# A layer kernel on eight cores: five large loads moved behind the second chunk's keys, three of them cut into slices of 2 KB

## Chip, cores, metric

One Trainium2 chip, a program on all 8 cores. Each core works on 4 of the 32 sequences and holds all the weights; the cores exchange nothing. The metric is the time of one execution in device microseconds, which is that of the slowest core.

## Reference

The input `x` has 32 sequences of 256 tokens with 256 channels, float32; `cond_8` gives 8 weights for each sequence. With the helper functions left out:

```python
y = einsum('btc,oc->bto', x, W_base) + b_base + 2 * einsum('bter,eor,be->bto', einsum('btc,erc->bter', x, As), Bs, cond)
q, k, v = (silu(short_conv(y @ W.T, conv)) for W, conv in ...)   # 4 taps, 16 heads of 16
q, k = l2norm(q), l2norm(k)
beta = sigmoid(y @ Wb.T)
for t in tokens:                                    # delta rule, state S of 16 x 16 for a head
    v_new = (v[t] - k[t] @ S) * beta[t]
    S = S + outer(k[t], v_new)
    o[t] = (q[t] / 4) @ S
x = x + (o * rsqrt(mean(o * o) + eps) * o_norm_w) @ Wo.T
w_bot = einsum('bg,got->bot', cond, weight * mask)  # a map of 256 x 256 for each sequence
z = einsum('bnt,bot->bno', x, w_bot) + bias
h = square(relu(einsum('bsd,fd->bsf', z, W_fc)))    # 1024 hidden
drive = einsum('bsf,df->bsd', h, W_proj)
out = x + (spikes of 5 steps of a leaky neuron driven by drive) / 5
```

## The kernel before

A core's tokens are handled in four chunks of 64 tokens (for all 4 sequences), each chunk in four steps of 16 tokens for the recurrence (16 steps in all), and the feed-forward in eight windows of 32 tokens. The order of the work is written out by hand, one list for each engine: `PE_ORDER` (TensorE), `ACT_ORDER` (ScalarE), `DVE_ORDER` (VectorE) and `POOL_ORDER` (GpSimd). An entry such as `yb 2@2` is one step, for chunk 2, in PSUM bank 2 of a ring of five. An engine carries out its list strictly in order; each step waits at its head on semaphores of other engines. SyncE has no list but a queue of DMAs.

The steps that matter here:

- `yb c` (line 824) multiplies chunk c by `WbaseT`, eight matmuls of 128x256; `yl c` (line 833) adds the low-rank part. `k0`, `k1`, `v0`, `v1`, `q0`, `q1` (line 849) project to keys, values and queries. `gram`, `k_tok`, `v_tok`, `score` and `qn` (line 875) are groups of 64 short matmuls each.
- `kpair c` on ScalarE (line 667; `kfirst` for chunk 0) applies silu to the convolved keys of chunk c and writes `k_pair`. It raises `kpair_ready` to c + 1.
- On GpSimd, `length c` (line 356) is a power, `inv0` to `inv3` eliminate a triangular system of the chunk, `root w` (line 378) is a reciprocal root for window w, `mask 0` multiplies the map by its mask, and `output 0` (line 371) scales `WoT` by the norm's weights. `POOL_ORDER` has `length 1, output 0, inv0 1, inv1 1, inv2 1, inv3 1, root 0, mask 0`.
- `output 0` begins with `pool.wait_ge(late_loaded, 48)`. The semaphore gets 16 from each of the loads of `WoT`, `WfcT` and `WprojT`, so the step needs all three, though it reads only `WoT`.
- `turn 1` on VectorE (line 471) turns the inverse of chunk 1, which `solve 4` on TensorE needs. `normal 0` on VectorE (line 559) uses `root 0`; TensorE's `oT 0` and then `x2 0` follow it.
- `map j` on TensorE (line 1002) builds the map from `region` (the map's weights) and waits for `map_loaded` to be 32, that is for `region` and `maskT`. `fc0`, `fc1` (line 1032) and `drive` (line 1044) are the feed-forward.

The weights come in with these DMAs, in this order: from ScalarE `AsT`, `WbaseT`, `BsT`, `WbetaT`; from SyncE the first chunk of `x`, `col`, the key weights and constants, then after `base_loaded` the second chunk, the value and query weights, constants, chunks 3 and 4, and then five large loads: `region` (2048 KB, 16 KB for a partition), `maskT` (256 KB, 2 KB), `WoT` (256 KB, 2 KB), `WfcT` (1024 KB, 8 KB) and `WprojT` (1024 KB, 8 KB). Nothing keeps these five back. Behind them on SyncE's queue are only the eight stores of the output, one for each window.

Of the kernel before, what the change touches and what calls it, by code (L numbers as in the profile page):

```python
# [12 lines left out]
P = 128  # L13
# [63 lines left out]
    root 6"""  # L77


def pieces(plan):  # L80

    out = []
    for piece in plan.replace("\n", " ").split(","):
        name, _, bank = piece.strip().partition("@")
        kind, number = name.split()
        out.append((kind, int(number), int(bank) if bank else None))
    return out
# [25 lines left out]

def build(nc, x, consts, columns, w_as, w_bs, w_base, w_qkv, w_beta, w_o, w_map, mask_map, w_fc, w_proj, out):
    NW, _, CB, B, _ = out.shape
    T = NW * WIN
    C = CB * P
    F = w_fc.shape[2]
    FB = F // P
    D = RANK  # L120
    PAIRS = C // (2 * D)
# [8 lines left out]
    assert B * 2 * STEP == P and LANES == 32 and Q * 32 == P and NW * WIN == T  # L130

    PE_PLAN, ACT_PLAN, DVE_PLAN, POOL_PLAN = map(pieces, (PE_ORDER, ACT_ORDER, DVE_ORDER, POOL_ORDER))

    with ExitStack() as ctx:
        def sb(name, shape):
            return ctx.enter_context(nc.sbuf_tensor(name, shape, F32))
# [19 lines left out]
        WoT = sb("WoT", [P, 2, C])  # L156
        WfcT = sb("WfcT", [P, CB, F])
        WprojT = sb("WprojT", [P, FB, C])
# [4 lines left out]
        region = sb("region", [P, OG * C])  # L163
        map_w = region[:, :].rearrange("p (g t) -> p g t", g=OG)
# [39 lines left out]
        state = sb("state", [P, 2, CB * B, Q * D])  # L204
# [56 lines left out]
        def rows_of(b):  # L261
            return slice(b * 32, (b + 1) * 32)
# [50 lines left out]
        @block.sync  # L313
        def _(sp):
            sp.dma_start(xT[:, 0, :, :, :], x[:, 0, :, :, :]).then_inc(x_loaded[0], 16)
            sp.dma_start(col[:, :], columns).then_inc(col_loaded, 16)
            sp.dma_start(WqkvT[:, 0, :, :], w_qkv[:, 0, :, :]).then_inc(weight_loaded["k"], 16)
            sp.dma_start(cst[:, 0:FIRST_CONST], consts[:, 0:FIRST_CONST]).then_inc(const_loaded, 16)
            sp.wait_ge(base_loaded, 16)
            sp.dma_start(xT[:, 1, :, :, :], x[:, 1, :, :, :]).then_inc(x_loaded[1], 16)  # L320
            sp.dma_start(WqkvT[:, 1, :, :], w_qkv[:, 1, :, :]).then_inc(weight_loaded["v"], 16)
            sp.dma_start(WqkvT[:, 2, :, :], w_qkv[:, 2, :, :]).then_inc(weight_loaded["q"], 16)
            sp.dma_start(cst[:, FIRST_CONST:], consts[:, FIRST_CONST:]).then_inc(triangle_loaded, 16)
            sp.dma_start(xT[:, 2, :, :, :], x[:, 2, :, :, :]).then_inc(x_loaded[2], 16)
            sp.dma_start(xT[:, 3, :, :, :], x[:, 3, :, :, :]).then_inc(x_loaded[3], 16)
            sp.dma_start(map_w, w_map).then_inc(map_loaded, 16)
            sp.dma_start(maskT[:, :, :], mask_map).then_inc(map_loaded, 16)
            sp.dma_start(WoT[:, :, :], w_o).then_inc(late_loaded, 16)
            sp.dma_start(WfcT[:, :, :], w_fc).then_inc(late_loaded, 16)
            sp.dma_start(WprojT[:, :, :], w_proj).then_inc(late_loaded, 16)  # L330
            for g in range(NW):
                sp.wait_ge(out_ready, g + 1)
                sp.dma_start(out[g].rearrange("p a b t -> p (a b t)"), out_sb[:, g % 2, :]).then_inc(out_stored[g % 2], 16)
            for r in range(2):
                sp.wait_ge(out_stored[r], 16 * (NW // 2))

        @block.gpsimd
        def _(pool):
# [20 lines left out]
            def mask_map_rows(_):  # L359
                pool.wait_ge(map_loaded, 32)  # L360
                for a in range(CB):
                    for j in range(2):
                        evicted(pool, ("map", 2 * a + j))
                    last = pool.tensor_tensor(
                        mapT[:, a, :, :], mapT[:, a, :, :],
                        maskT[:, a, :].rearrange("p (u o) -> p u o", u=1).broadcast_to([P, B, C]), ALU.mult)
                last.then_inc(map_ready, 1)

            def scale_output(_):
                pool.wait_ge(late_loaded, 48)  # L370
                pool.tensor_scalar(WoT[:, :, :], WoT[:, :, :], normcol, 1.0, ALU.mult, ALU.mult).then_inc(wo_ready, 1)
# [427 lines left out]
        def _(pe):  # L799
# [66 lines left out]
            def place(a, b, i):  # L866
                return (a * B + b) * SC + i
# [79 lines left out]
            def answer_state(s):  # L947
                c = s // SC
                if s % SC == 0 or s == 1:
                    pe.wait_ge(qpar_ready, c + 1)  # L950
                if s % 2 == 0 and s:
                    pe.wait_ge(ocopy_ready, s // 2)
                pe.wait_ge(state_ready, s)
                for a in range(CB):
                    for b in range(B):
                        at = (s % 2) * P + a * 64
                        last = pe.matmul(banks[rows_of(b), ANSWER, at:at + 64], q_par[:, c % 2, place(a, b, s % SC), :, :],
                                         state[:, s % 2, a * B + b, :], start=(a == 0), stop=False, skip_group_check=True)
                last.then_inc(from_state, 1)

            def answer_own(s):
# [75 lines left out]
            def drives(g, j):  # L1037
# [8 lines left out]
                if j:  # L1046
                    filled(name, last)

            STEPS = {"h": rank_sums, "yb": base, "yl": lora, "beta": project_beta, "gram": grams,
                     "k_tok": key_tokens, "v_tok": value_tokens, "score": score, "qn": query_sums, "ks": from_keys,  # L1050
                     "solve": solve, "add": add_state, "qs": answer_state, "own": answer_own, "oT": answer_channels,
                     "x2": after_attention, "map": map_rows, "z_tok": z_tokens, "z": z_channels,
                     "fc0": lambda g: hidden(g, 0, 0), "fc0b": lambda g: hidden(g, 0, 1), "fc1": lambda g: hidden(g, 1, 0),
# [88 lines left out]
```

## Time and profile before

| | |
|---|---|
| median of 3 runs | 221.86 us (207.49, 221.86, 223.32) |
| profiled execution | 209.33 us |
| its span, slowest core | 206.8 us |
| spans of all cores | 199.7 to 206.8 us |
| TensorE busy in the slowest core | 192.8 us, 5140 matmuls and 5140 weight loads |
| VectorE, ScalarE, GpSimd busy | 117.3, 103.2, 108.2 us |
| DMA | 9.18 MB, 44 GB/s over the span |

The span goes from the first to the last instruction of a core. In the tables and rows PE is TensorE, PEld its weight loads, DVE VectorE, ACT ScalarE, POOL GpSimd and SP SyncE; SPq is SyncE's queue of DMAs. L824 is line 824 of the kernel before. "Issue" as a releaser means that the engine waited for nothing that the profile shows. The granted clock (PEclk) is in parts of 2.4 GHz.

### The profile page before, as it was taken

To read this page: it belongs to the slowest core of one execution; us is meant where nothing else is said; L and a number is where in the kernel's file an instruction comes from. 1 tells how busy PE (TensorE), PEld (TensorE's weight loads), DVE (VectorE), ACT (ScalarE), POOL (GpSimd) and SP (SyncE) were. 2 spreads that over 40 slices of the span, in tenths; PEclk is the share of its full clock that TensorE was granted. 3 is DMA by queue.
4 is the path that set the end of the run, shared out by engine and by line. 5 is a ranking of instruction groups with operands and counts; after the bars stand their busy time and mean duration, and the time that the engine had idled before them with its cause. 6 is when DMAs were issued, how large, how long until landed. Compare 5 with 4: busy or idle time off the path is not lost.

```text
span 206.6 us, 11313 instructions; the slowest of 8 cores (199.7 to 206.8 us)
## 1 busy us (share of the span) xinstructions
PE 192.8 (93%) x5140; PEld 164.0 (79%) x5140; DVE 117.3 (57%) x262; ACT 103.2 (50%) x203; POOL 108.2 (52%) x154
## 2 busy tenths in 40 slices
PE   7779997999899999899999999999999999999990
PEld 2557774777787879687988888889889999898990
DVE  0147793399995756984348643489333736250534
ACT  2049598497969279855517432233532232364240
POOL 8100399889888743998895799875031050000000
PEclk9999996999999999999999999999999999999999
DMA  4699970000000000000000000000000000000010
GB/s 117 170 205 322 330 295 8 5 3 5 3 3 6 3 3 6 3 6 3 3 8 30 3 6 3 3 32 3 29 3 6 29 3 8 29 0 3 0 51 25
DMA packets 3934, 9.18 MB, mean 44 GB/s; under 512 B 688, under 2 KB 2224, under 8 KB 3504
## 3 DMA queue, kind: packets, MB, share of 16 engines
q1 hardware_dynamic: 3312, 7.88, 12.7%
q8 instruction: 40, 0.66, 1.4%
q10 hardware_dynamic: 576, 0.59, 0.9%
q14 instruction: 6, 0.05, 0.1%
HBM read 7.42 MB, written 1.05 MB: 41 GB/s over the span
## 4 chain that ended last, share of the span: by engine, by line
PE 82%; DMA 7%; DVE 6%; issue 2%; SPq 1%; ACT 0%; ACTq 0%
PE banks L1032 15%; PE banks L1044 15%; PE banks L875 8%; PE banks L849 7%; PE banks L971 5%; PE banks L927 5%; DMA xT<-x 4%; PE banks L990 4%; PE banks L1013 4%; PE banks L1002 4%; DVE acc L423 3%; DMA WbaseT<-w_base 3%; PE banks L942 3%; PE banks L910 2%; PE banks L824 2%
## 5 line engine op out<-in xcount | busy, mean ns | idle before, releaser
L423 DVE SCALAR_TENSOR_TENSOR acc<-banks,col,acc 128x256 f32<-128x256 f32 x72 | 34.2, 482 | 9.8 <-ACT acc L628 8.1
L1032 PE MATMUL banks<-zT,WfcT 128*128 128x128 f32 x256 | 32.9, 279 | 0.3 <-issue 0.3
L378 POOL TENSOR_TENSOR o_root<-o_var,cst 128x16 f32<-128x16 f32 x7 | 20.3, 2901 | 24.1 <-DVE o_var L539 12.7
L1044 PE MATMUL banks<-hid,WprojT 128*128 128x128 f32 x256 | 32.2, 279 | 0.0
L1032 PEld LDWEIGHTS banks<-zT,WfcT 128*128 128x128 f32 x256 | 30.1, 192 | 1.1 <-issue 0.4
L1044 PEld LDWEIGHTS banks<-hid,WprojT 128*128 128x128 f32 x256 | 29.7, 192 | 1.0 <-issue 0.4
L849 PE MATMUL banks<-yT,WqkvT 128*128 128x268 f32 x96 | 26.2, 405 | 1.3 <-ACT yT L616 0.9
L772 ACT ACTIVATE hid<-banks 128x512 f32<-128x512 f32 x16 | 9.5, 596 | 27.0 <-PE banks L1032 27.0
L297 POOL TENSOR_TENSOR lower<-lower,low_tmp 128x28 f32<-128x28 f32 (+6 forms) x56 | 20.5, 366 | 4.4
L356 POOL TENSOR_TENSOR length<-key_ss,cst 128x32 f32<-128x32 f32 x4 | 21.7, 5424 | 0.1
L295 POOL TENSOR_TENSOR low_tmp<-lower 128x28 f32<-128x28 f32 (+6 forms) x56 | 19.1, 342 | 4.2
L849 PEld LDWEIGHTS banks<-yT,WqkvT 128*128 128x128 f32 x96 | 16.7, 188 | 5.8 <-ACT yT L616 1.3
L517 DVE TENSOR_TENSOR u_wide<-banks,cst 128x512 f32<-128x512 f32 x16 | 11.0, 687 | 14.2 <-PE banks L927 14.2
L526 DVE TENSOR_TENSOR state<-banks,cst 128x512 f32<-128x512 f32 x15 | 10.3, 689 | 11.5 <-PE banks L942 11.5
L628 ACT ACTIVATE acc<-banks,col 128x256 f32<-128x256 f32 x24 | 11.1, 474 | 7.6 <-PE banks L849 7.3
L288 POOL TENSOR_TENSOR lower<-grams,gamma 128x512 f32<-128x512 f32 x4 | 4.2, 1058 | 19.9 <-DVE gamma L459 19.9
L581 DVE SCALAR_TENSOR_TENSOR counts<-drive,counts 128x256 f32<-128x256 f32 x28 | 12.1, 433 | 1.0
L971 PE MATMUL banks<-u_wide,scores 32*32 32x16 f32 x1024 | 12.1, 180 | 0.1
L971 PEld LDWEIGHTS banks<-u_wide,scores 32*32 32x32 f32 x1024 | 10.3, 105 | 1.7 <-issue 0.2
L927 PEld LDWEIGHTS banks<-resid,inv_tok 32*32 32x32 f32 x960 | 9.6, 105 | 2.5 <-issue 1.0
L927 PE MATMUL banks<-resid,inv_tok 32*32 32x16 f32 x960 | 11.2, 180 | 0.1
L687 ACT ACTIVATE q_pair<-acc 32x512 f32<-32x512 f32 x16 | 10.0, 628 | 1.8 <-DVE acc L423 1.6
(99 smaller groups left out, 326.4 us busy)
## 6 DMA issues: line engine op xcount, KB each, us to landing
region<-w_map SPq DMA_DIRECT2D x1, 2048.0 KB, 13.6
xT<-x SPq DMA_DIRECT2D x4, 256.0 KB, 7.1
WfcT<-w_fc SPq DMA_DIRECT2D x1, 1024.0 KB, 16.6
WprojT<-w_proj SPq DMA_DIRECT2D x1, 1024.0 KB, 19.2
out<-out_sb SPq DMA_DIRECT2D x8, 128.0 KB, 1.7
WqkvT<-w_qkv SPq DMA_DIRECT2D x3, 256.0 KB, 6.1
WbaseT<-w_base ACTq DMA_DIRECT2D x1, 256.0 KB, 6.2
maskT<-mask_map SPq DMA_DIRECT2D x1, 256.0 KB, 14.7
```

What stands on the lines that cost most here:

```text
L295: then(eng.tensor_tensor(tmp, rows[:, :, j + 1:STEP, j:j + 1].broadcast_to(shape), rows[:, :, j:j + 1, 0:j].broadcast_to(shape), ALU.mult))
L297: then(eng.tensor_tensor(rows[:, :, j + 1:STEP, 0:j], rows[:, :, j + 1:STEP, 0:j], tmp, ALU.add))
L356: pool.tensor_tensor(length[:, :], key_ss[:, c % 2, :, :].rearrange("p u t -> p (u t)"), const["half"].broadcast_to([P, 2 * STEP]), ALU.po ...
L378: pool.tensor_tensor(o_root[:, w % 2, :], o_var[:, w % 2, :], const["neg_half"].broadcast_to([P, 2 * PAIRS]), ALU.pow).then_inc(root_ready ...
L423: ins = dve.scalar_tensor_tensor(out=part, in0=src[:, :, k:k + CHUNK], scalar=taps[:, n, a, k:k + 1], in1=part, op0=ALU.mult, op1=ALU.add)
L581: a = tick(dve.scalar_tensor_tensor(out=count, in0=spikes_of, scalar=e, in1=count, op0=ALU.is_gt, op1=ALU.add))
L849: last = pe.matmul(dst[:, 0:B * LAP], WqkvT[:, "kvq".index(s), k, a * P:(a + 1) * P], yT[:, k, :, c * CHUNK:c * CHUNK + LAP], start=(k == ...
L875: last = pe.matmul(dst[rows_of(b), at:at + width], stationary[:, place(a, b, i), :, :], moving(a, b, i), start=True, stop=True, skip_group ...
L927: last = pe.matmul(banks[rows_of(b), CHAIN, P + l * D:P + (l + 1) * D], inv_tok[rows_of(b), c % 2, lane, :, :], rhs, start=True, stop=True ...
L971: last = pe.matmul(banks[rows_of(b), ANSWER, at:at + D], scores[rows_of(b), c % 2, lane, :, :], u_wide[rows_of(b), s % 2, b, here], start= ...
L1032: last = pe.matmul(dst[:, f * P:(f + 1) * P], WfcT[:, k, at:at + P], zT[:, g % 2, k * P:(k + 1) * P], start=(k == 0), stop=(k == CB - 1), ...
L1044: last = pe.matmul(dst[:, a * P:(a + 1) * P], WprojT[:, f, a * P:(a + 1) * P], hid[:, g % 2, f, :], start=(f == 0 and a == 0), stop=(f == ...
```

## The change

SyncE waits for `kpair_ready` to be 2 before it issues the five large loads. Three of them (`region`, `WfcT`, `WprojT`) are laid out in memory as slices: slice j holds 2 KB for each of the 128 partitions, and the DMA goes through partitions and slices, so that each contiguous piece is 2 KB. What stands in SBUF afterwards is the same. `F` is taken from the new shape. One flag in `answer_state` changes: the matmul of an odd step no longer carries `start`.

```diff
-    F = w_fc.shape[2]
+    PIECE = w_fc.shape[2]
+    F = w_fc.shape[0] * PIECE // CB
...
-            sp.dma_start(map_w, w_map).then_inc(map_loaded, 16)
+            sp.wait_ge(kpair_ready, 2)
+            sp.dma_start(region[:, :].rearrange("p (j x) -> p j x", x=PIECE), w_map.rearrange("j p x -> p j x")).then_inc(map_loaded, 16)
             sp.dma_start(maskT[:, :, :], mask_map).then_inc(map_loaded, 16)
             sp.dma_start(WoT[:, :, :], w_o).then_inc(late_loaded, 16)
-            sp.dma_start(WfcT[:, :, :], w_fc).then_inc(late_loaded, 16)
-            sp.dma_start(WprojT[:, :, :], w_proj).then_inc(late_loaded, 16)
+            sp.dma_start(WfcT[:, :, :].rearrange("p k f -> p (k f)").rearrange("p (j x) -> p j x", x=PIECE), w_fc.rearrange("j p x -> p j x")).then_inc(late_loaded, 16)
+            sp.dma_start(WprojT[:, :, :].rearrange("p f c -> p (f c)").rearrange("p (j x) -> p j x", x=PIECE), w_proj.rearrange("j p x -> p j x")).then_inc(late_loaded, 16)
...
-                                         state[:, s % 2, a * B + b, :], start=(a == 0), stop=False, skip_group_check=True)
+                                         state[:, s % 2, a * B + b, :], start=(a == 0 and s % 2 == 0), stop=False, skip_group_check=True)
...
+    def in_pieces(w):
+        return w.reshape(P, -1, 512).transpose(1, 0, 2)
...
-        "w_map": a["L0_cond2_weight"].reshape(groups, C // rows, rows, C).transpose(0, 2, 1, 3).reshape(P, C // rows, C),
+        "w_map": in_pieces(a["L0_cond2_weight"].reshape(groups, C // rows, rows, C).transpose(0, 2, 1, 3).reshape(P, -1)),
         "mask_map": split(a["L0_cond2_mask"]),
-        "w_fc": split(a["L0_ffn_W_fc"]),
-        "w_proj": split(a["L0_ffn_W_proj"]),
+        "w_fc": in_pieces(split(a["L0_ffn_W_fc"])),
+        "w_proj": in_pieces(split(a["L0_ffn_W_proj"])),
```

## Rows read from the trace of the kernel before

**Rows 1.** Spans and granted clocks of cores, four of eight

```profile
core 3: 206.6 us, clock 0.992
core 4: 199.7 us, clock 0.994
core 5: 206.8 us, clock 0.986
core 6: 205.0 us, clock 0.994
```

**Rows 2.** Page, chain that ended last, share of the span by engine

```profile
PE 82%; DMA 7%; DVE 6%; issue 2%; SPq 1%; ACT 0%; ACTq 0%
```

**Rows 3.** Timeline of TensorE, core 5: start, us, line, idle before and releaser

```profile
30.39 1.02 PE L824 MATMUL banks<-xT,WbaseT 128*128 128x256 f32 x4
33.78 2.07 PE L824 MATMUL banks<-xT,WbaseT 128*128 128x256 f32 x4 [2.36 <-issue]
35.65 1.78 PE L833 MATMUL banks<-ranks,BsT 128*128 128x256 f32 x4
...
60.61 1.89 PE L1002 MATMUL banks<-pick_cond,region 128*128 128x64 f32 x16
```

**Rows 4.** Timeline of TensorE: two rows of core 4, two of 3, one of 6

```profile
28.92 1.13 PE L824 MATMUL banks<-xT,WbaseT 128*128 128x256 f32 x4
29.89 1.03 PE L833 MATMUL banks<-ranks,BsT 128*128 128x256 f32 x4
...
32.47 1.84 PE L824 MATMUL banks<-xT,WbaseT 128*128 128x256 f32 x4 [1.90 <-issue]
34.10 1.91 PE L833 MATMUL banks<-ranks,BsT 128*128 128x256 f32 x4
...
31.74 1.13 PE L824 MATMUL banks<-xT,WbaseT 128*128 128x256 f32 x4 [1.77 <-issue]
```

**Rows 5.** Page, DMA: all packets by size; the queue of instructions

```profile
DMA packets 3934, 9.18 MB, mean 44 GB/s; under 512 B 688, under 2 KB 2224, under 8 KB 3504
...
q8 instruction: 40, 0.66, 1.4%
```

**Rows 6.** Timeline of SyncE's queue, core 5: first and last of the five loads

```profile
10.40 0.62 SPq L326 DMA_DIRECT2D region<-w_map  x1
...
13.77 1.80 SPq L330 DMA_DIRECT2D WprojT<-w_proj  x1
```

**Rows 7.** DMA issues of core 5: KB each, median us from issue to landing

```profile
WprojT<-w_proj SPq DMA_DIRECT2D x1, 1024.0 KB, 20.1
out<-out_sb SPq DMA_DIRECT2D x8, 128.0 KB, 1.7
```

**Rows 8.** Windows of core 5: us, each engine's busy time, PEclk, DMA share, GB/s

```profile
16.00:34.00 18.00, 15.54 (x306) 12.43 (x305) 15.02 (x37) 15.30 (x34) 8.61 (x7) 0.99 0.81 269
34.00:36.00 2.00, 2.00 (x5) 1.62 (x6) 0.90 (x2) 1.97 (x4) 1.69 (x6) 0.50 0.03 8
14.00:16.00 2.00, 2.00 (x10) 1.65 (x9) 1.19 (x3) 0.95 (x2) 0.00 (x0) 1.00 0.91 178
...
46.00:60.00 14.00, 13.33 (x464) 10.41 (x464) 13.47 (x27) 11.52 (x21) 12.98 (x17) 1.00 0.02 5
```

**Rows 9.** Timeline of ScalarE, core 5: the step `kpair 1`

```profile
31.36 2.54 ACT L667 ACTIVATE k_pair<-acc 32x512 f32<-32x512 f32 x4
```

**Rows 10.** Timeline of GpSimd, core 5: `length 1` and `output 0`

```profile
46.49 5.43 POOL L356 TENSOR_TENSOR length<-key_ss,cst 128x32 f32<-128x32 f32 x1
51.91 0.70 POOL L371 TENSOR_SCALAR WoT<-WoT,col 128x512 f32<-128x512 f32 x1
```

**Rows 11.** Windows of core 4, columns as in rows 8

```profile
10.00:12.00 2.00, 1.66 (x7) 1.42 (x8) 0.00 (x0) 0.73 (x2) 0.00 (x0) 1.00 1.07 379
```

**Rows 12.** Timelines of GpSimd and VectorE, core 4: `root 0` and `normal 0`

```profile
66.03 2.91 POOL L378 TENSOR_TENSOR o_root<-o_var,cst 128x16 f32<-128x16 f32 x1
...
69.57 1.98 DVE L559 TENSOR_TENSOR o_tok<-o_copy,o_root 128x256 f32<-128x256 f32 x1
```

## The prediction, made before the changed kernel ran

> **What bounds the kernel now.** I read the spans of the cores first. The slowest core sets the time, and three of them lie close together: core 5 at 206.8 us, core 3 at 206.6 and core 6 at 205.0, while core 4 needs 199.7 for the same program [rows 1]. The execution took 209.33 us, so 2.5 us lie outside the span. The three runs shown have their median at 221.86 and their lowest at 207.49; the profiled execution stands by the lowest, 5.6% under the median, and everything below is worked out for an execution like it.
>
> The chain of waits that ended last is 82% TensorE and 7% DMA [rows 2]. So time is saved where TensorE stands still. The second view is therefore TensorE's own timeline, with the question why core 5 is 7 us behind core 4. In the middle of one step (`yb 2`, line 824, eight matmuls that need nothing new after the first) core 5 stops after four matmuls and resumes 2.36 us later, released by "issue", which is to say by nothing that the profile shows [rows 3]. Core 3 stops at the same matmul for 1.90 us, core 6 for 1.77 us, core 4 not at all [rows 4]. What is missing there is not data. The queue of kind "instruction" gives the candidate: 40 packets with 0.66 MB [rows 5]. The program has 5140 matmuls and 5140 weight loads; 0.66 MB over 10280 is 64 bytes each, so these packets are about TensorE's own program, 16.5 KB at a time, and one of them comes late here.
>
> Late against what is shown by the sync queue and the DMA issues. The map weights are issued at 10.40 us and the projection weights, the last of five loads, at 13.77 [rows 6]; those land 20.1 us later, at 33.9 [rows 7]. TensorE resumes at 33.78. From 16 to 34 us the DMA engines are 81% busy with 269 GB/s, and from 34 to 36 us they are idle at 8 GB/s [rows 8]. So the stop ends with the bulk load, not with any step of the kernel. It has a second price: in the 2 us behind the stop the granted clock is 0.50, that is 1.2 GHz [rows 8]. The four remaining matmuls take 2.07 us where core 4 takes 1.13, and the next step 1.78 where core 4 takes 1.03 [rows 3, 4].
>
> **Part 1: the bulk load leaves the stretch before 34 us.** SyncE now waits until the second chunk's keys are in `k_pair`. In core 5 that ScalarE step starts at 31.36 us and takes 2.54, so the wait passes at 33.9 [rows 9]. It doesn't hang on the late instruction packet, since ScalarE ran through the stop. On SyncE's queue only the five loads and the eight output stores stand behind the wait; the stores need results far later. What goes: in core 5 2.36 + (2.07 - 1.13) + (1.78 - 1.03) = 4.05 us; in core 3 1.90 + (1.84 - 1.13) + (1.91 - 1.03) = 3.5 us; in core 6, whose clock didn't fall, 1.77 us. The spans would be 206.8 - 4.05 = 202.75, 206.6 - 3.5 = 203.1 and 205.0 - 1.77 = 203.2. The gain of the kernel is that of the last of these: 206.8 - 203.2 = **3.6 us**, less than core 5's own, because core 6 is next. I take the saved time as kept to the end: core 4, without the stop, shows what follows, and its later steps stand earlier by the whole difference.
>
> **Part 2: the load lies over the stretch from 34 to about 52 us.** TensorE needs instruction packets there as well, and more of them, since its steps of 64 short matmuls use them up faster. The slices make each descriptor 2 KB in place of 16 KB (map) and 8 KB (the other two). The trace has no stretch with slices behind a packet of instructions. The bounds: nothing, as in core 4, where the packet came in time beside the load of 8 KB rows [rows 4]; or 2.36 us and one more fall of the clock, as in core 5 [rows 3]. A gain is excluded, since the stop itself is already taken as gone. A late stop may be partly hidden, because VectorE is busy for 13.47 of the 14 us from 46 to 60 [rows 8]. I take 0.4 us, near core 4: the load of before covered some 20 us with only one stop in it.
>
> The Trainium skill ("DMA: Bandwidth & Descriptors", section "Queues, rings and completion order") says that a DMA engine goes round its queues by the packet, some 9 to 17 descriptors at a time. Estimated from that page and the 269 GB/s of rows 8 over 16 engines, eight descriptors of 8 KB hold an instruction packet up for 3.9 us, and 17 of 2 KB for at most 2.1 us. By that rule the 0.4 us would be 0. No run here has shown it yet.
>
> **Part 3: the last load lands late for GpSimd.** This is the wait that can take the place of the old one. GpSimd's step `output` scales `WoT` and first waits for all three of the output and feed-forward loads. Behind it on GpSimd stand the elimination of the second chunk, the first reciprocal root and the mask of the map; behind these wait VectorE's `turn 1` and `normal 0` and TensorE's `solve 4` and `oT 0`. In core 5 GpSimd comes to it at 46.49 + 5.43 = 51.9 us, without a wait today [rows 10]. The five loads have 2048 + 256 + 256 + 1024 + 1024 KB = 4.72 MB. An output store of 128 KB takes 1.7 us to landing [rows 7]; less about 0.4 us for its bytes at 300 GB/s this leaves 1.3 us of overhead for a DMA. At 269 GB/s, the rate with all cores loading [rows 8], the bytes take 17.5 us and the last lands at 33.9 + 1.3 + 17.5 = 52.7: 0.8 us late. At 379 GB/s, which core 4 reached from 10 to 12 us, when its loads had rows of 2 KB [rows 11], they take 12.5 us and nothing is late. At 178 GB/s, core 5's lowest 2 us of the bulk [rows 8], they take 26.5 us and land at 61.7. I take 17.0 us, near the first, since that row has the same bytes and the same eight cores, and a thin tail in it: 0.3 us late. The slack behind it is small. In core 4 the root ends at 66.03 + 2.91 = 68.94 and `normal 0` starts at 69.57 [rows 12], so 0.6 us may be lost unseen in a core without the stop. I charge the 0.3 all the same.
>
> The map's own multiplies (line 1002) start at 60.61 in core 5 [rows 3], 4 us earlier after the change. Map and mask lead the queue; 2.36 MB at 269 GB/s land by 44. They are in time even at 178 GB/s (48.5).
>
> **Parts at nothing.** Eight times the descriptors cost SyncE issue time: the map's issue took 0.62 us with 128 rows [rows 6], so eight times that is 5 us, beside 17 us of transfer and with nothing else for SyncE to do. If it were not hidden it would add to Part 3 alone. The changed `start` flag of line 958, the shape of `F` and the order of the arrays in memory add no instruction.
>
> **The sum.** 203.2 + 0.4 + 0.3 = 203.9 us of span, and with 2.5 us outside it **206.4 us** against 209.33: 1.4% less. A measurement of this kernel can tell about 2% from no change, that is below 205.1 or above 213.5.
>
> **Rivals.** *More is gained.* If the slow cores are slow in what follows only because of the stop, core 5 would end like core 4 with the later start of its keys. Core 4's span of 199.7 and a lag of 2.5 us (core 5 comes to the fifth matmul of `yb 2` at 30.39 + 1.02 = 31.41, core 4 at 28.92 [rows 3, 4]) give 202.2, with nothing lost in Parts 2 and 3: 204.7. For it: core 6 lost only 1.8 us at the stop and is 5.3 behind core 4. Against it: those losses lie in places where no load runs, so the change can't remove them.
>
> *The gain moves.* The load's stops come back in the dense stretch, two of the size of core 5's with a slow clock behind one (2 x 2.36 + 1.7 = 6.4, of which I let VectorE hide half), or GpSimd is held for some 4 us. Either takes back 3.2: 203.2 + 3.2 + 0.3 + 2.5 = 209.2. For it: TensorE starts 464 matmuls in the 14 us from 46 to 60 against 306 in the 18 us from 16 to 34 [rows 8], so with 128 to a packet four packets fall into the load now, and the queue is the same. Against it: rows 4. That the slices don't reach the queue as 2 KB belongs here; the packet counts of the page would show it.
>
> *Slower.* GpSimd's `output` waits for the late landing of the feed-forward weights, and everything behind it moves one for one. By the row of 178 GB/s the landing is 9.8 us after GpSimd's arrival, less 0.6 of slack is 9.2, so the span is 203.2 + 9.2 + 0.4 = 212.8 and the time 215.3. It takes the whole gain of 3.6 us from 4.2 us of lateness on (landing at 56.1, 226 GB/s), and shows as slower from 8.4 us on (188 GB/s). For it: GpSimd's arrival doesn't move, and only 18 us lie between the wait and it. Against it: the same cores moved 269 GB/s over 18 us with larger rows, and 379 GB/s with rows of 2 KB.
>
> The Trainium skill speaks for this rival. "DMA: Bandwidth & Descriptors", section "Rules for kernel authors", tells the author to issue a DMA early, compute, and wait for it late. The loads of before obey it, with 18 us between landing (33.9) and use (51.9), and rows 3 show what it cost; the change gives those 18 us up.
>
> **How the numbers follow.** The forecast of 206.4 has a chance of 0.55, with a range of its own from 205.2 to 208.2 (Part 2 from 0 to about 1.2, Part 3 from 0 to 0.8, and half a per cent of the execution itself). More gained, 204.7: 0.20. The gain moves, 209.2: 0.14. Slower, 215.3: 0.11. So faster by over 2%: 0.23 (the second case and the edge of the first); within 2%: 0.66; slower: 0.11. Like for like with the profiled execution the time should lie between 204.0 and 210.5. But two of the three runs shown are 6 to 7% above it for one and the same kernel, and the change doesn't touch what sets them apart; less the same 3 us such a run would read 219 to 220. If the median falls on one again, as it does for the kernel before, it lies there. With such a median left out more than 2 in 10 would be missed, so the range goes from 204.0 to 220.5.
>
> **What would show it.** TensorE's timeline should have eight matmuls of `yb 2` in one piece in all cores, and a clock of 1.00 from 34 to 36 us. The windows should show about 10 GB/s from 20 to 34 us and 250 GB/s or more from 35 to 52. GpSimd's `output` should start at 51 to 53 us in the slowest core; an idle time before it, released by a DMA, is the new wait and its length the price. Idle time by "issue" of over 1 us on TensorE between 35 and 52 us would be Part 2. Packets of 8 KB and more should fall from 430 (3934 less 3504 [rows 5]) to about 46, those of the instructions. The prediction is wrong if `output` starts after 56, if the stop at `yb 2` is still there (then it was no matter of the load), or if the stop is gone and the end doesn't move.

## The result and the profile after

The changed kernel takes 214.35 us (median of 6 runs, 213.59 to 215.78), the kernel before 209.42 us on the same chip (median of 6, 207.47 to 223.32). The ratio is **1.031 [1.026, 1.037]**: slower, where 206.4 us and a small gain were forecast. The profiled execution took 214.0 us against 209.33, so it can stand beside the forecast like for like. Every ratio is against the kernel before in the same group of runs and leaves out, of either kernel, executions in which the cores of one die took longer at a lower clock and those over 1.5% above the lowest of their kernel; in the group of the first four kernels below some cores of the kernel before stood near 220 us at a clock of 0.85 in all seven executions, so no ratio of those four is used (two would read 0.96).

The first view is again that of the spans (answers to [rows 1]; same cores).

```profile
core 3: 211.2 us, clock 0.979
core 4: 210.7 us, clock 0.981
core 5: 206.1 us, clock 0.986
core 6: 211.9 us, clock 0.974
```

Core 4, which had been 7 us ahead, is now 11 us longer than before; core 5, which had set the time, is about where it was. The clock is lower in three of the four and the same in core 5. The chain of waits and the DMA lines of the page come next (answer to [rows 2, 5]).

```profile
PE 87%; issue 4%; ACT 3%; DMA 2%; DVE 2%
...
DMA packets 5598, 9.18 MB, mean 43 GB/s; under 512 B 688, under 2 KB 2224, under 8 KB 5552
```

The slices did what the change says: 5598 - 5552 = 46 packets of 8 KB and more are left, as forecast. But "issue" has gone from 2% of the chain to 4%, and TensorE from 82% to 87%. So the third view is TensorE's timeline in the slowest core, core 6 (start, duration, line; in brackets idle before and releaser; answers to [rows 3, 4]; each line number is 3 more than before, so `yb` is L827).

```profile
22.51 3.91 PE L852 MATMUL banks<-yT,WqkvT 128*128 128x268 f32 x16
...
27.71 1.07 PE L878 MATMUL banks<-cst,v_par 128*32 128x64 f32 x64
28.72 1.18 PE L852 MATMUL banks<-yT,WqkvT 128*128 128x268 f32 x4
29.74 1.89 PE L827 MATMUL banks<-xT,WbaseT 128*128 128x256 f32 x8
...
42.92 0.39 PE L852 MATMUL banks<-yT,WqkvT 128*128 128x268 f32 x1 [1.65 <-issue]
43.24 0.72 PE L878 MATMUL banks<-cst,q_sq 128*32 128x4 f32 x64
43.89 2.16 PE L852 MATMUL banks<-yT,WqkvT 128*128 128x268 f32 x4
45.97 1.71 PE L878 MATMUL banks<-cst,v_par 128*32 128x64 f32 x58
51.62 0.43 PE L878 MATMUL banks<-cst,v_par 128*32 128x64 f32 x6 [3.94 <-issue]
51.99 3.94 PE L852 MATMUL banks<-yT,WqkvT 128*128 128x268 f32 x8
55.72 2.81 PE L827 MATMUL banks<-xT,WbaseT 128*128 128x256 f32 x8
```

Three things are to be seen. At 29.74 `yb 2` is one row of eight matmuls: the old stop is gone. At 42.92 and 51.62 there are two new ones, 5.6 us together, again released by nothing that the profile shows, and again in the middle of a step. And between them lie 1 + 64 + 4 + 58 = 127 matmuls. The instruction packets were worked out as 128 matmuls each, and a record can be missing: that fits two packets in a row that came late, though no row shows such a packet itself. The next stop of core 6, at 89.86 us, stands 1139 matmuls further on, or about nine times 127. The second stop stands before the last six matmuls of a `v_tok`, and it stands before the same six in all eight cores (in core 1 at 52.08 us with 4.07 us idle, in core 3 at 50.64 with 5.82).

The windows show what stood behind the stops (us, busy time of TensorE, its loads, VectorE, ScalarE and GpSimd, PEclk, DMA share, GB/s; answers to [rows 8]).

```profile
20.00:34.00 14.00, 13.92 (x329) 11.41 (x328) 10.83 (x27) 11.41 (x24) 9.20 (x8) 1.00 0.02 4
34.00:36.00 2.00, 2.00 (x69) 1.50 (x68) 0.97 (x2) 1.95 (x4) 1.66 (x5) 1.00 0.16 44
36.00:42.00 6.00, 5.28 (x111) 3.83 (x110) 5.53 (x12) 5.85 (x13) 4.98 (x14) 1.00 0.92 269
42.00:47.00 5.00, 4.08 (x109) 2.83 (x112) 3.95 (x11) 2.87 (x6) 4.39 (x10) 0.69 0.98 271
47.00:52.00 5.00, 1.06 (x37) 0.73 (x29) 1.91 (x2) 1.21 (x2) 4.29 (x1) 0.84 0.87 317
52.00:56.00 4.00, 4.00 (x12) 3.13 (x10) 0.00 (x0) 0.03 (x1) 1.47 (x2) 0.50 0.10 34
```

The load moved as planned, from 4 GB/s before the wait to 269 to 317 behind it. The granted clock is 1.00 until the first stop, 0.69 over the five us behind it, and 0.50 (1.2 GHz) over the four us behind the second. VectorE, which I had expected to cover half of a stop, is itself idle: 1.91 us of work in the five from 47, none in the four from 52. It waits for ScalarE, and ScalarE for TensorE's projections:

```profile
DVE acc L426 <- ACT acc L631: 16.4, 6, 7.6
ACT acc L631 <- PE banks L852: 14.3, 10, 7.7
```

(Waits of core 6: us in total, times, longest.) In the kernel before the same two waits of core 6 are 8.4 and 6.9 us in total. GpSimd's `output` and the DMA before it are next, and then the only two idle times of TensorE in core 6 from 52 to 90 us (answer to [rows 10, 7]).

```profile
45.86 5.43 POOL L359 TENSOR_TENSOR length<-key_ss,cst 128x32 f32<-128x32 f32 x1
54.53 0.70 POOL L374 TENSOR_SCALAR WoT<-WoT,col 128x512 f32<-128x512 f32 x1 [3.25 <-DMA WprojT<-w_proj]
```

```profile
WprojT<-w_proj SPq DMA_DIRECT2D x1, 1024.0 KB, 18.0
```

```profile
61.51 1.10 PE L817 MATMUL banks<-xT,AsT 128*128 128x256 f32 x4 [0.28 <-DVE acc L426]
...
89.86 0.35 PE L945 MATMUL banks<-u_wide,k_tok 128*32 128x64 f32 x9 [0.56 <-issue]
```

GpSimd stood for 3.25 us, so the load did land late; but TensorE, 3.9 us and more behind by then, never waits in this stretch for what hangs on GpSimd; nor does it in core 1, where `output` waited for 4.0 us. The other cores show the same pattern: stops that sum to 5.0, 6.8, 4.3, 6.9, 7.2, 4.9, 5.6 and 4.6 us in cores 0 to 7, the mean 5.7, against a mean of 1.4 before; and waits of `output` of 0 to 4.0 us.

**The account of core 6.** Before, its span without its stop was 203.2. Stops: 1.65 + 3.94 = 5.6 us. Slow clock, against the rows at full clock in the same trace: four projections 2.16 - 1.18 = 1.0; 58 short matmuls 1.71 - 58/64 x 1.07 = 0.7; eight projections 3.94 - 3.91/2 = 2.0; `yb 3` 2.81 - 1.89 = 0.9; together 4.6 us. That makes 203.2 + 10.2 = 213.4, and the span is 211.9. The missing 1.5 us were not hidden under the stops but made up later, as the first multiply by `WoT` in core 6 shows, before and after:

```profile
77.97 1.16 PE L990 MATMUL banks<-oT,WoT 128*128 128x128 f32 x8
87.00 1.16 PE L993 MATMUL banks<-oT,WoT 128*128 128x128 f32 x8
```

It starts 9.0 us later, 10.8 with the old stop of 1.77 taken off. From there to the end of the span it is 127.0 us before and 124.9 after; in the other cores 123.8 to 125.8 before and 123.9 to 125.6 after. So the loss arises ahead of this point in every core.

### The profile page after: what moved, and what is told of

The parts are those of the page before. It is cut to its first block, busy times and chain, and to the rows that moved or that the text cites. A ratio compares the mean times of both kernels' runs of the same rounds, so it can differ in the third digit from the quotient of the medians.

```text
span 211.9 us, 11313 instructions; the slowest of 8 cores (205.9 to 211.9 us)
## 1 busy us (share of the span) xinstructions
PE 196.2 (93%) x5140; PEld 167.2 (79%) x5140; DVE 117.1 (55%) x262; ACT 102.8 (49%) x203; POOL 108.5 (51%) x154
## 2 busy tenths in 40 slices
DMA packets 5598, 9.18 MB, mean 43 GB/s; under 512 B 688, under 2 KB 2224, under 8 KB 5552
## 4 chain that ended last, share of the span: by engine, by line
PE 87%; issue 4%; ACT 3%; DMA 2%; DVE 2%
PE banks L1035 15%; PE banks L1047 15%; PE banks L852 13%; PE banks L878 9%; PE banks L930 5%; PE banks L974 5%; PE banks L993 4%; PE banks L1016 4%; PE banks L1005 4%; PE banks L827 3%; PE banks L945 2%; DMA AsT<-w_as 2%; PE banks L913 2%; PE banks L960 2%; ACT k_pair L649 1%
## 5 line engine op out<-in xcount | busy, mean ns | idle before, releaser
L852 PE MATMUL banks<-yT,WqkvT 128*128 128x268 f32 x96 | 29.0, 439 | 2.6 <-issue 1.6
L852 PEld LDWEIGHTS banks<-yT,WqkvT 128*128 128x128 f32 x96 | 18.4, 205 | 5.8 <-ACT yT L619 1.3
L974 PEld LDWEIGHTS banks<-u_wide,scores 32*32 32x32 f32 x1024 | 10.2, 105 | 1.8 <-issue 0.5
```

The source lines that it names most:

```text
L852: last = pe.matmul(dst[:, 0:B * LAP], WqkvT[:, "kvq".index(s), k, a * P:(a + 1) * P], yT[:, k, :, c * CHUNK:c * CHUNK + LAP], start=(k == ...
L974: last = pe.matmul(banks[rows_of(b), ANSWER, at:at + D], scores[rows_of(b), c % 2, lane, :, :], u_wide[rows_of(b), s % 2, b, here], start= ...
```

## The experiments

Theory **A**: whatever moved the load over the dense stretch pays; bulk transfers that are queued hold up TensorE's instruction packets. It splits into **A1**, it counts how much is queued for the DMA engines at once, and **A2**, it counts that a load runs there at all. **B**: the slices of 2 KB do harm. **C**: the late landing before `output`. The stops given below are sums of TensorE's idle times released by "issue" before 60 us, as a mean over the eight cores; by that count the kernel before has 1.4 us and the changed one 5.7.

### One part of the change alone

**The wait alone**, rows of 16 and 8 KB as before.

```diff
+            sp.wait_ge(kpair_ready, 2)
             sp.dma_start(map_w, w_map).then_inc(map_loaded, 16)
```

> The wait for the second chunk's keys alone, with the loads in their old shape (rows of 16 and 8 KB). Theory A (instruction packets come late behind the bulk load, whatever its rows): stops of TensorE by issue of 4 to 5 us between 40 and 55 us as in the changed kernel, span 210 to 212, ratio to the kernel before about 1.03. Theory B (the slices do the harm: more descriptors in the rings hold the packets up longer): the stops shrink to the 1.2 to 2.4 us of the kernel before, ratio about 1.00 to 1.01. Theory C (the late landing at GpSimd's output step): the wait of 0.6 to 3.3 us there stays, ratio about 1.02, whatever the stops do.

Three of its five executions took 213.26 to 214.44 us. A second group gives the ratio:

> The wait alone, with the rows of before (16 and 8 KB), repeated because the runs of the kernel before in its first job were disturbed. If the place of the load costs everything (A), its ratio is that of the whole change, 1.02 to 1.035, with stops of 4 to 5 us in each core. If the slices of 2 KB cost a part (B), it is at least 0.01 lower, 1.00 to 1.02.

213.1 us, ratio 1.025 [1.019, 1.031]; stops 5.0 us in the first profile and 5.1 in the second. TensorE and GpSimd of core 7 in the second:

```profile
41.09 0.39 PE L850 MATMUL banks<-yT,WqkvT 128*128 128x268 f32 x1 [1.08 <-issue]
48.97 0.44 PE L876 MATMUL banks<-cst,v_par 128*32 128x64 f32 x6 [4.72 <-issue]
```

```profile
51.73 0.69 POOL L372 TENSOR_SCALAR WoT<-WoT,col 128x512 f32<-128x512 f32 x1 [1.74 <-DMA WprojT<-w_proj]
```

The same two stops, the second before the same six matmuls, with no slice anywhere. The wait carries most of the slowdown or all of it. The difference to the whole change, 0.6%, is inside the intervals; what the slices do visibly is to make the last landing later (`WprojT` lands 15.1 to 18.3 us after its issue, here 14.1 to 16.3; waits of `output` up to 4.0 us, here up to 1.7).

**The slices alone**, the whole change without the wait.

```diff
-            sp.wait_ge(kpair_ready, 2)
```

> The slices of 2 KB alone, issued where the kernel before issues them. Theory A: the stop at the fifth matmul of yb 2 stays at 1 to 2.5 us, ratio 0.99 to 1.01. Theory B: a stop of 4 us or more at yb 2 in most cores and a slower clock behind it, ratio 1.01 to 1.02. If slices help, as round-robin by the packet has it: no stop at yb 2 in any core, ratio about 0.985. Theory C expects no wait at GpSimd's output step and nothing else.

Its lowest run, 207.81 us, is at the level of the kernel before; more the times don't say. The stop at `yb 2` is still there, in core 5:

```profile
31.57 2.07 PE L826 MATMUL banks<-xT,WbaseT 128*128 128x256 f32 x4 [3.27 <-issue]
```

It stands in the four cores with a granted clock of 0.967 to 0.998, 0.3 to 3.3 us long, and in none of the other four, whose clock was 0.85. So slices don't keep a packet from being late.

**The flag alone.**

```diff
-                                         state[:, s % 2, a * B + b, :], start=(a == 0), stop=False, skip_group_check=True)
+                                         state[:, s % 2, a * B + b, :], start=(a == 0 and s % 2 == 0), stop=False, skip_group_check=True)
```

> The kernel before with the changed start flag alone. All theories: ratio 1.00 within its interval, and the stop at yb 2 unchanged.

The lowest run was 206.98 us (before: 206.16 to 207.47 the lowest in other groups), the stops 1.1 us: no cost to be seen.

### The wait at `output` taken away

The changed kernel, with `output 0` moved behind `root 0`, so that GpSimd asks for the weights 20 us later.

```diff
-    inv0 0, length 0, inv1 0, inv2 0, inv3 0, length 1, output 0, inv0 1, inv1 1, inv2 1, inv3 1, root 0, mask 0, root 1,
+    inv0 0, length 0, inv1 0, inv2 0, inv3 0, length 1, inv0 1, inv1 1, inv2 1, inv3 1, root 0, output 0, mask 0, root 1,
```

> The changed kernel with GpSimd's output step moved behind the second chunk's elimination and the first root, so that nobody waits for the late landing. Theory C: all of the 3 per cent comes back, ratio about 1.00. Theory A: the stops by issue stay at 4 to 5 us and hold TensorE longer than GpSimd was held, so at most 0 to 1 us comes back, ratio 1.025 to 1.03.

The lowest run took 214.03 us. In a second group:

> The changed kernel with GpSimd's output step behind the first root, timed again. Theory C (GpSimd's wait is the price): ratio about 1.00. Theory A (TensorE's stops are the price, and the wait at GpSimd lies under them): 1.025 to 1.035, as the changed kernel's 1.031, though nobody waits for the late landing.

213.93 us, ratio 1.020 [1.009, 1.032]; stops 5.2 us. GpSimd and TensorE of core 6:

```profile
76.42 0.70 POOL L374 TENSOR_SCALAR WoT<-WoT,col 128x512 f32<-128x512 f32 x1
```

```profile
43.95 0.39 PE L852 MATMUL banks<-yT,WqkvT 128*128 128x268 f32 x1 [1.94 <-issue]
52.10 0.43 PE L878 MATMUL banks<-cst,v_par 128*32 128x64 f32 x6 [3.40 <-issue]
```

`output` runs without a wait, the stops stay and the kernel is still slower, by 0.9% at the lower end of the interval. C is not the main cause; a share of about 1% can't be excluded, as the intervals overlap.

### How much is queued at once

For the next kernels the five loads are cut into 18 DMAs of 256 KB with rows of 2 KB, issued in the order of before, and what varies is how many may be in flight and where they start. `output` stands behind `root 0` as above, but for the two kernels of which it is said otherwise. **Two in flight, behind the second chunk's keys:**

```diff
+            sp.wait_ge(kpair_ready, 2)
+            loads = [(map_w[:, 2 * j:2 * j + 2, :], w_map[:, 2 * j:2 * j + 2, :]) for j in range(OG // 2)]
+            loads += [(maskT[:, :, :], mask_map), (WoT[:, :, :], w_o)]
...
+            for i, (dst, src) in enumerate(loads):
+                if i >= 2:
+                    sp.wait_ge(turn_loaded[i % 2], 16 * (i // 2))
+                sp.dma_start(dst, src).then_inc(turn_loaded[i % 2], 16)
```

> The late place of the changed kernel (after the second chunk's keys), but 18 DMAs of 256 KB with two in flight, and GpSimd's output step moved behind the first root so that it waits for nobody. Theory A1: the stops of 4 to 5 us between 40 and 55 us go down to 1 us or less, span 202 to 204, ratio 0.98 to 0.99 to the kernel before. Theory A2: they stay at 3 us or more, ratio 1.02.

209.84 us, ratio **1.004 [0.997, 1.010]**; stops 1.4 us. A1 had expected more, a ratio of 0.98 to 0.99. **The same 18, all queued at once:**

```diff
-            for i, (dst, src) in enumerate(loads):
-                if i >= 2:
-                    sp.wait_ge(turn_loaded[i % 2], 16 * (i // 2))
-                sp.dma_start(dst, src).then_inc(turn_loaded[i % 2], 16)
+            for i, (dst, src, landed) in enumerate(loads):
+                sp.dma_start(dst, src).then_inc(landed, 16)
```

> The control for the one with two in flight: the same 18 DMAs of 256 KB at the late place, the same moved output step, but all queued at once. Theory A1 (what is queued holds the instruction packets up): stops of 4 to 5 us and a slower clock behind them, ratio 1.02 to 1.03. If it was the cutting into 256 KB that helped and not the pacing: stops under 1.5 us, ratio 1.00.

214.22 us, ratio 1.011 [0.997, 1.025]; stops 5.5 us. The interval leaves both theories open. In a second group:

> The same kernel as the one with 18 DMAs of 256 KB all queued behind the second chunk's keys, with GpSimd's `output` behind the first root; its first interval, 1.011 [0.997, 1.025], left both theories standing. If what is already queued holds up TensorE's instructions (A1), its stops are again 4 us and more in every core (sum of 5 us a core) and the ratio lies clearly over 1, at 1.01 to 1.03, against 1.0035 for the same 18 DMAs with two in flight. If the order of GpSimd's steps and the cut into 256 KB cure most of it (B and C together), the ratio is 1.00 to 1.01 and the interval includes 1.

214.87 us, ratio **1.033 [1.028, 1.039]**; stops 3.9 us. Core 5 of this repeat, its slowest (214.0 us), TensorE and windows:

```profile
44.83 0.51 PE L855 MATMUL banks<-yT,WqkvT 128*128 128x268 f32 x1 [2.48 <-issue]
52.74 0.44 PE L881 MATMUL banks<-cst,v_par 128*32 128x64 f32 x6 [2.50 <-issue]
```

```profile
44.00:48.00 4.00, 3.17 (x69) 2.13 (x68) 1.81 (x6) 0.63 (x2) 3.55 (x8) 0.62 0.98 267
48.00:52.00 4.00, 2.24 (x59) 1.68 (x58) 3.21 (x4) 2.51 (x4) 4.00 (x1) 0.50 0.97 340
52.00:56.00 4.00, 3.26 (x13) 2.44 (x14) 0.00 (x0) 0.00 (x0) 3.61 (x7) 0.50 0.39 143
```

and core 5 with two in flight:

```profile
44.36 0.31 PE L885 MATMUL banks<-cst,v_par 128*32 128x64 f32 x6 [0.47 <-issue]
54.33 0.61 PE L885 MATMUL banks<-cst,q_sq 128*32 128x4 f32 x51 [0.64 <-issue]
```

```profile
44.00:48.00 4.00, 3.64 (x21) 3.07 (x22) 3.89 (x7) 3.68 (x7) 3.92 (x3) 1.00 0.51 132
48.00:52.00 4.00, 3.88 (x213) 3.11 (x213) 3.52 (x8) 3.86 (x7) 3.92 (x3) 1.00 0.48 139
52.00:56.00 4.00, 3.36 (x106) 2.51 (x105) 3.93 (x9) 1.73 (x4) 3.37 (x9) 1.00 0.44 109
```

The same DMAs over the same stretch, the same order on GpSimd: with all in the queue TensorE starts 141 matmuls in the twelve us from 44 and the clock goes to 0.50, with two in flight 340 at full clock. A2 falls as first put: a load over the dense stretch costs little, if little of it is queued. It also lasts longer, to about 66 us in core 5, beyond the 60 us of the count; up to 75 us the stops are 2.2 us with two in flight, 1.5 in the kernel before and 5.7 in the changed one. **Four in flight:**

```diff
-                if i >= 2:
-                    sp.wait_ge(turn_loaded[i % 2], 16 * (i // 2))
-                sp.dma_start(dst, src).then_inc(turn_loaded[i % 2], 16)
+                if i >= 4:
+                    sp.wait_ge(turn_loaded[i % 4], 16 * (i // 4))
+                sp.dma_start(dst, src).then_inc(turn_loaded[i % 4], 16)
```

> Late place, 18 DMAs of 256 KB, four in flight, output step moved. Theory A1: in between, stops of about 1.5 to 3 us, ratio 1.005 to 1.02. If only an endless queue hurts: as with two in flight, 1.00.

210.88 us, ratio 1.002 [0.995, 1.008]; stops 2.2 us, the longest 1.6. Core 6:

```profile
34.00:38.00 4.00, 4.00 (x105) 2.91 (x106) 3.68 (x8) 3.83 (x10) 3.33 (x9) 1.00 0.86 275
38.00:44.00 6.00, 4.64 (x137) 3.43 (x138) 5.64 (x14) 4.80 (x10) 5.00 (x14) 1.00 0.76 225
44.00:48.00 4.00, 4.00 (x31) 3.10 (x35) 3.38 (x5) 3.21 (x6) 4.00 (x2) 1.00 0.85 244
```

With four the rate is 225 to 275 GB/s, close to that of the changed kernel, and the clock stays. From two to four in flight the rate nearly doubles and the stops grow by 0.8 us; from four to all queued the rate grows less (267 and 340 GB/s in the windows above) and the stops by 1.7 to 3.3 us. That speaks for the amount queued more than for the rate, but both rise together and no run holds one of them fixed.

The ratios of the paced kernels say less than they seem to, because their executions spread widely. Median against median over all executions of a group, two in flight cost 0.7% (209.84 against 208.35 us), four 1.0% (210.88 against 208.83) and the first group of all queued 2.6% (214.22 against 208.83). The order is the same, but a cost of about 1% with two or four in flight isn't excluded.

**Two in flight from the old place**, `output` left where it was:

```diff
-            sp.wait_ge(kpair_ready, 2)
```

> The same with two DMAs of 256 KB in flight: twice the rate, about 250 GB/s, the last lands at about 30 us, as before. Theory A1: no stop at yb 2 or one under 0.7 us, since the queue holds 32 KB for an engine in place of up to 295 KB; ratio 0.98 to 0.99. Theory A2: a stop at yb 2 as in the kernel before, 1 to 2.4 us, since the rate is nearly the same; ratio about 1.00.

208.42 us, ratio 1.002 [0.998, 1.007]; stops 1.5 us, the longest in core 1:

```profile
45.15 0.31 PE L884 MATMUL banks<-cst,v_par 128*32 128x64 f32 x6 [2.47 <-issue]
```

A1 had expected 0.98 to 0.99 and no stop over 0.7 us at `yb 2`; the longest there is 1.1 us. At the old place the shorter queue leaves the sum of the stops as it was (1.5 against 1.4 us): the load takes longer, to about 44 us (113 GB/s from 38 to 44 us in core 1, 9 from there on), so it reaches the dense stretch and stops appear there.

**One in flight from the old place**, `output` left where it was:

```diff
+            for i, (dst, src, landed) in enumerate(loads):
+                done = i - 1 + 1
+                if done > 0:
+                    sp.wait_ge(map_loaded if done <= 9 else late_loaded, 16 * (done if done <= 9 else done - 9))
+                sp.dma_start(dst, src).then_inc(landed, 16)
```

> The kernel before with its five large loads cut into 18 DMAs of 256 KB, issued from the old place on, each only when the one before has landed. A DMA of 256 KB should take about 2 us (1.3 of overhead and 0.7 for its bytes), so the last lands at about 10.4 + 36 = 46 us, ahead of GpSimd's output step at 51.9. Theory A1 (instruction packets wait behind what is already queued for the DMA engines): no stop by issue over 0.5 us anywhere, since at most one DMA is queued; ratio 0.98 to 0.99. Theory A2 (they wait because the bandwidth is used, whatever the queue): stops stay near 1 to 2 us, ratio about 1.00.

229.28 us, ratio **1.107 [1.100, 1.114]**. The stops are the smallest of all, 0.6 us, but GpSimd of core 5 shows

```profile
71.44 0.69 POOL L379 TENSOR_SCALAR WoT<-WoT,col 128x512 f32<-128x512 f32 x1 [22.52 <-DMA WprojT<-w_proj]
```

```profile
WprojT<-w_proj SPq DMA_DIRECT2D x4, 256.0 KB, 3.8
```

One DMA of 256 KB takes 2.8 us (those of the map) to 3.8 us (these) from issue to landing, that is 94 to 69 GB/s, and the last lands at 71 us; 2 us each and 46 us were expected. This is my rival "slower" in pure form: its mechanism is real, at 22 us of lateness. **The same with `output` behind `root 0`:**

```diff
-    inv3 0, length 1, output 0, inv0 1, inv1 1, inv2 1, inv3 1, root 0, mask 0, root 1,
+    inv3 0, length 1, inv0 1, inv1 1, inv2 1, inv3 1, root 0, output 0, mask 0, root 1,
```

> The early place, one DMA of 256 KB in flight, and the output step moved behind the first root, so that the landing at 65 to 71 us meets GpSimd at about 70. With one in flight the stops by issue were 0.2 to 1.2 us. Theory A1: nothing is left of the stop at yb 2 and nothing takes its place, ratio 0.985 to 0.995. Against it: the landing holds GpSimd's output step and the mask behind it by a few us, ratio 1.00 to 1.02.

209.15 us, ratio 0.997 [0.991, 1.003]; stops 0.7 us, `output` waits at most 4.3 us. Moving one step of 0.7 us on GpSimd takes back all of the 11%. A1 had expected 0.985 to 0.995. It is the best of the study, and not measurably faster than the kernel before: nothing here beats it.

## Why the prediction was wrong

**Part 1** (the stop at `yb 2` goes, 3.6 us gained). Right in its mechanism: the stop is gone in all eight cores, and the clock of core 6 from 34 to 36 us is 1.00. Its size isn't shown as kept, and no kernel here tests it alone. With two in flight the stops sum to as much as before the change (1.4 and 1.5 us against 1.4), so 1.004 and 1.002 say nothing of it. With one in flight and `output` late they sum to 0.7; that ratio is 0.997 and its interval ends at 0.991, which is 1.9 us. The 3.6 us were also taken off a single execution, of 209.33 us, while the kernel before has executions from 206.16 us on and medians of 208.35 and 208.83 in its two largest groups: its best ones are already at the forecast. How much of the 3.6 us a typical execution had to give is open.

**Part 2** (0.4 us for the load over the dense stretch) is **the step that failed**. I took the value "near core 4", whose packets had come in time beside the load, in a stretch where TensorE starts 17 matmuls in a us; the dense stretch needs nearly twice as many. In core 6 the term is 211.9 - 203.2 = 8.7 us in place of 0.4 (5.6 of stops, 4.6 of slow clock, less 1.5 made up later). The upper bound was one stop of 2.36 us and one fall of the clock. It was too low because a stop in one core was taken as the largest that a queue can make; in fact the second stop alone is 2.6 to 5.8 us long, and two packets fall late in one load. The rival "the gain moves" named just this mechanism and the packets (128 matmuls each, four of them under the load), but gave 209.2: it let VectorE hide half of 6.4 us, and VectorE hangs on TensorE's projections.

I had set a rule beside that term, the Trainium skill's "DMA: Bandwidth & Descriptors", section "Queues, rings and completion order": an engine changes queue after each packet of some 9 to 17 descriptors, from which slices of 2 KB would hold a packet of instructions for an estimated 2.1 us at most. The trace doesn't agree with that estimate. The second stops are 2.6 to 5.8 us in the changed kernel and 2.7 to 4.9 in the two groups with the wait alone and rows of 8 and 16 KB; smaller descriptors brought nothing, less in the queue did. Whether a packet of instructions has to wait for more than one such turn, no row shows.

**Part 3** (last landing 0.3 us late) had the right mechanism and too small a size: 0 to 4.0 us, three cores at 2.8 to 3.3 and one at 4.0. In core 6 the load began at 33.26 us and landed at 54.5; forecast were 33.9 and 52.2. It costs little, as TensorE is late by more. The claim that 0.6 us is all the slack behind it fails with that: the slack had grown with the stops.

**Rival "slower"** forecast the right side by the wrong cause. The landing in the slowest core, 54.5 us, lies below the 56.1 from which it would have taken the gain; the 4.7 us between the two profiled executions come from Part 2. **Parts at nothing**: the flag shows no cost. The issue of the map with 1024 rows took 0.38 us, not the 5 I allowed for, and all five were issued by 38.6 (SyncE's queue in core 6):

```profile
33.26 0.38 SPq L329 DMA_DIRECT2D region<-w_map  x1
...
36.41 2.19 SPq L333 DMA_DIRECT2D WprojT<-w_proj  x1
```

Of the things named ahead as showing a step wrong, "idle time by issue of over 1 us on TensorE between 35 and 52 us would be Part 2" is what the timeline shows.

That 214.35 us lies inside the stated range, 204.0 to 220.5, is luck: its upper end was drawn for executions near 222 us, not for this mechanism. Like for like the bounds were 204.0 to 210.5, and the profiled execution took 214.0.

## What to carry to other kernels

A large load that "nobody waits for" can still stop an engine with a long unrolled program, in all likelihood because its instructions come through the same DMA engines: look for idle time released by nothing in the middle of a step, and count instructions between two such stops. Before such a load is moved to a place where more instructions run, bound how much of it is in flight (here two to four DMAs of 256 KB took most of the loss away, four of them at 225 to 275 GB/s), look where the longer load then ends, and put the step that waits for its end as late as its readers allow. When a cost is bounded by one case seen in the trace, scale it with what drives it (here the matmuls started in a us) before it is called an upper bound.

## What the runs showed of the hardware

- TensorE, with 5140 matmuls and 5140 weight loads to run, stood still for up to 6.0 us while 4.7 MB were queued (18 DMAs all queued, core 7). The places are fixed: in the changed kernel before the last six matmuls of one `v_tok` in 8 of 8 cores, and 127 matmuls earlier, before the last of a group of eight projections, in 6 of 8. All kernels that queue the whole load at the new place stop before the same six in every core.
- Short stops of the same kind stand where nothing is loaded. With two in flight core 6 has two, 126 matmuls apart, while the DMAs move 4 to 8 GB/s; the kernel before has the second of them too, with 0.86 us in core 6. So a bulk load lengthens such stops, and isn't needed for one:

```profile
78.43 0.88 PE L885 MATMUL banks<-cst,k_par 128*32 128x64 f32 x48 [0.37 <-issue]
82.35 0.33 PE L952 MATMUL banks<-u_wide,k_tok 128*32 128x64 f32 x9 [0.82 <-issue]
```

- The second stops of the changed kernel end before the load does: in core 6 at 51.62 us, while `output` is let go by the last landing at 54.53; in the seven cores whose `output` waited the distance is 2.2 to 2.9 us. That fits a packet that comes only with the tail of what was queued ahead; no row shows the order in the queue itself, so it is an inference.
- Behind the long stop of core 6 the granted clock was 0.50 for 4 us and more, and the slow clock cost nearly as much as the stops (4.6 beside 5.6 us in core 6). With two or four DMAs in flight the windows shown have 1.00.
- In the windows shown the same 4.7 MB went at 267 to 340 GB/s all queued, 225 to 275 with four DMAs of 256 KB in flight, 109 to 139 with two. The Trainium skill ("DMA: Bandwidth & Descriptors", section "Rules for kernel authors") tells to take 1 MiB and more for a DMA where bandwidth is the aim. Here the size alone made no difference to be seen: all queued, 18 DMAs of 256 KB reached 267 and 340 GB/s, those of 1 and 2 MB 269 to 317. And the time of this kernel didn't follow the rate, since bandwidth wasn't what it lacked.
